# Attention and routed experts on one core: pads behind the eighth load, attention's copy on ScalarE, the choice of experts in two slots

### What is the reference?

```python
xn = _layernorm(x)
Q, K, V = xn @ Wq, xn @ Wk, xn @ Wv
s = softmax(causal(Q @ K.T) / math.sqrt(64)) @ V
logits = xn @ Wg + bg
one_hot = jax.nn.one_hot(jnp.argmax(logits, axis=-1), 8)
h = gelu(jnp.einsum('td,edh->eth', xn, W1))       # 128 -> 512
y = jnp.einsum('eth,ehd->etd', h, W2)             # 512 -> 128
x = x + s * silu(jnp.einsum('etd,te->td', y, one_hot))
```

### What was edited?

SyncE loads eight items, writes the pads, and loads the items nine to thirteen behind them. ScalarE copies the attention's product out of PSUM, at the end of slot b+2, for all batches but 4 to 7; VectorE keeps those, in slot b+3. The choice of experts is cut: its first four operations stay in the slot before a group's last, the rest moves to the group's last slot. W1's scale is formed in slot 12, where it was slot 10; its high part goes as half an expert in each of the slots 13 to 28, where it was an expert in every second slot from 11; the low parts are in the slots 20 to 29 but 23 and 27, where they were in every second slot from 12. TensorE's summing of W1 stays in slot 10.

```diff
@@ -266,8 +266,16 @@
         def outs_of(k):
             return sum(16 if single(j) else 32 for j in range(k % RC, k + 1, RC))
 
+
+
         SUMS = 6
-        SPLIT = SUMS + 5
+        SCALES = SUMS + 6
+        HALVES = SCALES + 1
+        LOWS = (20, 21, 22, 24, 25, 26, 28, 29)
+
+
+        def on_scalar(b):
+            return b + 2 not in range(SUMS, SUMS + 4)
 
         @block.sync
         def _(sp):
@@ -309,7 +317,7 @@
 
             sp.wait_ge(table_ready, 1)
             rows_are_there(range(0, COUNTED))
-            for k in range(EARLY):
+            for k in range(RC):
                 load_item(k)
 
 
@@ -319,6 +327,8 @@
                                      max_val=e * REGION + TOKENS,
                                      skip_runtime_bounds_check_because="an expert has at most all tokens")
                 sp.dma_start(rows_at(end), pads).then_inc(pads_sent, 16)
+            for k in range(RC, EARLY):
+                load_item(k)
             sp.wait_ge(void_sent, 16)
             sp.wait_ge(pads_sent, 16 * E)
             rows_are_there(range(COUNTED, B))
@@ -475,12 +485,17 @@
                 act.activation(w1_lo[:, q, :], w1_all[:, es, :].rearrange("p e h -> p (e h)"), ACT.Abs,
                                accum_out=w_sum[:, q:q + 1]).then_inc(w_summed, 1)
 
-            def w1_hi_of(e):
-                if e == 0:
+            def att_out(b):
+                act.wait_ge(att_done, b + 1)
+                act.copy(rows[:, 2 * b:2 * b + 2, AT:SUM + 1],
+                         ATB[:, 0:2 * (D + 1)].rearrange("p (h d) -> p h d", h=2)).then_inc(att_ready, 1)
+
+            def w1_hi_of(e, q):
+                if e == 0 and q == 0:
                     act.wait_ge(scale_ready, 1)
-                act.activation(w1_hi[:, :, e * P:(e + 1) * P],
-                               w1_all[:, e, :].rearrange("p (c m) -> p c m", c=HC), ACT.Copy,
-                               scale=w_scale[:, 0:1]).then_inc(hi_ready, 1)
+                act.activation(w1_hi[:, 2 * q:2 * q + 2, e * P:(e + 1) * P],
+                               w1_all[:, e, 2 * q * P:2 * (q + 1) * P].rearrange("p (c m) -> p c m", c=2),
+                               ACT.Copy, scale=w_scale[:, 0:1]).then_inc(hi_ready, 1)
 
             def gelu(k):
                 s = k % 2
@@ -518,8 +533,10 @@
                     softmax(s)
                 if SUMS <= s < SUMS + 4:
                     sum_w1(s - SUMS)
-                if s - SPLIT in range(0, 2 * E, 2):
-                    w1_hi_of((s - SPLIT) // 2)
+                if 0 <= s - 2 < B and on_scalar(s - 2):
+                    att_out(s - 2)
+                if s - HALVES in range(2 * E):
+                    w1_hi_of((s - HALVES) // 2, (s - HALVES) % 2)
 
             for i, s in enumerate(SLOT):
                 if s is not None:
@@ -575,19 +592,13 @@
                 n = 2 * len(RT[g])
                 return view[:, g % 2, 0:E * (n + 1)].rearrange("p (e n) -> p e n", e=E)
 
-            def count(g):
-
+            def choose(g):
 
                 n = 2 * len(RT[g])
                 s = RT[g][0] % VR
                 shape = [P, n, E]
                 lg, top = logits[:, 0:n, :], best[:, 0:n]
-                ib, k = is_best[:, 0:n, :], key[:, 0:n]
-                c = table(chosen, g)
-                if g == 0:
-                    dve.tensor_copy(c[:, :, 0], base_f[:, :])
-                else:
-                    dve.tensor_copy(c[:, :, 0], table(running, g - 1)[:, :, 2 * len(RT[g - 1])])
+                ib = is_best[:, 0:n, :]
                 dve.wait_ge(v_ready, RT[g][-1] + 1)
                 then(dve.tensor_tensor(
                     lg, v[:, s:s + n // 2, :, 0:E].rearrange("p b h e -> p (b h) e"),
@@ -595,6 +606,18 @@
                 then(dve.tensor_reduce(top, lg, AX.X, ALU.max))
                 then(dve.tensor_tensor(ib, lg, top[:, :, None].broadcast_to(shape), ALU.is_ge))
                 then(dve.tensor_tensor(ib, ib, first_key[:, None, :].broadcast_to(shape), ALU.mult))
+
+            def count(g):
+
+
+                n = 2 * len(RT[g])
+                shape = [P, n, E]
+                ib, k = is_best[:, 0:n, :], key[:, 0:n]
+                c = table(chosen, g)
+                if g == 0:
+                    dve.tensor_copy(c[:, :, 0], base_f[:, :])
+                else:
+                    dve.tensor_copy(c[:, :, 0], table(running, g - 1)[:, :, 2 * len(RT[g - 1])])
                 then(dve.tensor_reduce(k, ib, AX.X, ALU.max))
                 then(dve.tensor_tensor(c[:, :, 1:n + 1].rearrange("p e n -> p n e"),
                                        first_key[:, None, :].broadcast_to(shape),
@@ -633,7 +656,7 @@
             def w1_lo_of(e):
                 if e == 0:
                     dve.wait_ge(scale_ready, 1)
-                dve.wait_ge(hi_ready, e + 1)
+                dve.wait_ge(hi_ready, 2 * (e + 1))
                 dve.scalar_tensor_tensor(w1_lo[:, :, e * P:(e + 1) * P],
                                          w1_all[:, e, :].rearrange("p (c m) -> p c m", c=HC),
                                          w_scale[:, 0:1], w1_hi[:, :, e * P:(e + 1) * P], ALU.mult,
@@ -774,7 +797,7 @@
                 last.then_inc(out_ready, 1)
 
             def slot(s):
-                if 0 <= s - 3 < B:
+                if 0 <= s - 3 < B and not on_scalar(s - 3):
                     att_out(s - 3)
                 if 0 <= s + 4 < B:
                     normalise(s + 4)
@@ -794,8 +817,10 @@
                         if g == 0:
                             dve.wait_ge(w_loaded, 80)
                             dve.wait_ge(consts_ready, 5)
+                        choose(g)
+                    if s == RT[g][-1]:
                         count(g)
-                if s == SUMS + 4:
+                if s == SCALES:
                     w_scales()
                 if s == COUNTED:
                     full_pairs()
@@ -803,8 +828,8 @@
                     take_pairs()
                 if s == COUNTED + 3:
                     name_pairs()
-                if s - SPLIT in range(1, 2 * E, 2):
-                    w1_lo_of((s - SPLIT) // 2)
+                if s in LOWS:
+                    w1_lo_of(LOWS.index(s))
                 if 0 <= s < B:
                     max_of(s)
                 for g in range(5, len(LN)):
@@ -904,7 +929,7 @@
                     pe.wait_ge(placed, g)
                 if RT[g][0] == COUNTED:
                     pe.wait_ge(ends_read, 1)
-                if RT[g][0] <= SUMS + 4 <= RT[g][-1]:
+                if RT[g][0] <= SCALES <= RT[g][-1]:
                     pe.wait_ge(scale_ready, 1)
                 c, r = (t[:, g % 2, 0:E * (n + 1)].rearrange("p (e n) -> p e n", e=E)[:, :, 1:n + 1]
                         for t in (chosen, running))
```

### Where does the old version spend its time?

The page is one execution under the profiler, slowest core; times in us unless marked ns, Lnnn a source line. Parts: engine busy times, 40 slices in busy tenths (PEclk is TensorE's granted clock), DMA queues, the critical chain, the costliest instruction groups (busy, mean ns, idle before and its releaser), DMA issues.

```text
span 257.8 us, 6050 instructions
## 1 busy us (share of the span) xinstructions
PE 219.8 (85%) x1783; PEld 203.8 (79%) x1783; DVE 180.0 (70%) x765; ACT 139.0 (54%) x323; POOL 154.4 (60%) x196
## 2 busy tenths in 40 slices
PE   0798999898989899888998990799999999999900
PEld 0587989797979798778987990699999999999900
DVE  4999797889899985726997660266666666666610
ACT  1376779686867678573554551055555555544400
POOL 7734767678787577734777552236666655566630
PEclk9999999999999999999999999599999999999975
DMA  5999964232424469923364795934455565666300
GB/s 148 294 273 349 307 216 161 75 144 104 155 95 153 155 206 377 338 72 118 61 218 133 237 335 158 309 94 124 135 161 156 162 168 159 178 180 193 108 0 0
DMA packets 33854, 45.19 MB, mean 175 GB/s; under 512 B 3979, under 2 KB 27791, under 8 KB 33824
## 3 DMA queue, kind: packets, MB, share of 16 engines
q1 hardware_dynamic: 26736, 27.82, 37.3%
q0 software_dynamic: 6368, 16.85, 18.1%
q10 hardware_dynamic: 720, 0.14, 0.3%
HBM read 24.39 MB, written 20.86 MB: 176 GB/s over the span
## 4 chain that ended last, share of the span: by engine, by line
PE 53%; DVE 23%; DMA 7%; issue 4%; SPq 4%; ACT 3%; POOL 1%; POOLq 1%
PE bank L979 17%; PE bank L961 4%; PE bank L962 4%; PE bank L963 4%; PE bank L881 3%; DVE rows L550 3%; PE bank L858 2%; PE bank L953 2%; DMA rows<-in_L_attn_X_dram 2%; PE bank L942 2%; PE bank L893 2%; PE bank L873 2%; PE bank L867 2%; SPq L318 2%; PE bank L895 2%
## 5 line engine op out<-in xcount | busy, mean ns | idle before, releaser
L413 POOL DMA_INDIRECT out_dram<-rows x71 | 69.3, 976 | 54.8 <-DVE rows L771 41.1
L401 POOL DMA_INDIRECT sorted_rows<-rows,place x64 | 63.6, 994 | 24.1 <-issue 15.6
L979 PE MATMUL bank<-w_sb,hidden 128*128 x568 | 71.4, 279 | 0.0
L979 PEld LDWEIGHTS bank<-w_sb,hidden 128*128 128x128 f32 x568 | 68.2, 196 | 0.1
L494 ACT ACTIVATE hidden<-bank,h_scale 128x512 f32<-128x512 f32 x64 | 42.9, 687 | 12.7 <-PE bank L963 12.6
L502 ACT ACTIVATE tanh_y<-bank 128x256 f32<-128x256 f32 (+1 forms) x39 | 14.2, 365 | 55.1 <-PE bank L979 55.1
L961 PE MATMUL bank<-xs_hi,w_hi 128*128 128x256 f16 x128 | 34.9, 273 | 1.2 <-DVE xs_lo L750 1.0
L963 PE MATMUL bank<-xs_hi,w_lo 128*128 128x256 f16 x128 | 34.9, 273 | 0.0
L962 PE MATMUL bank<-xs_lo,w_hi 128*128 128x256 f16 x128 | 34.9, 273 | 0.0
L759 DVE SCALAR_TENSOR_TENSOR y_gate<-tanh_y,bank 128x256 f32<-128x256 f32 (+1 forms) x39 | 15.5, 397 | 26.6 <-ACT tanh_y L502 26.3
L747 DVE TENSOR_SCALAR xs_hi<-bank 128x256 f16<-128x256 f32 x32 | 13.6, 423 | 20.9 <-PE bank L942 20.9
(11 more groups left out here) (160 smaller groups left out, 443.2 us busy)
## 6 DMA issues: line engine op xcount, KB each, us to landing
rows<-sorted_rows SPq DMA_DIRECT2D x32, 386.0 KB, 3.7
sorted_rows<-pad_row SPq DMA_DIRECT2D x9, 386.0 KB, 4.8
rows<-in_L_attn_X_dram SPq DMA_DIRECT2D x6, 512.0 KB, 7.2
w_all<-in_L_ffn_W_dram SPq DMA_DIRECT2D x1, 2048.0 KB, 11.6
w_sb<-in_L_ffn_W_dram SPq DMA_DIRECT2D x4, 512.0 KB, 10.4
rows<-in_L_ffn_W_dram SPq DMA_DIRECT2D x7, 256.0 KB, 3.2
rows<-sorted_rows SPq DMA_DIRECT2D x7, 193.0 KB, 2.5
out_dram<-rows POOLq DMA_INDIRECT x71, 3.3
```

Source lines behind the costliest of these rows:

```text
L401: pool.indirect_dma_start(out=buf[:, :], in_=rows[:, t, :], in_offset=None, out_offset=bass.IndirectOffsetOnAxis(ap=place[:, t:t + 1], axi ...
L413: pool.indirect_dma_start(out=out_rows, in_=tile_in[:, k % RC, h, 0:D], in_offset=None, out_offset=bass.IndirectOffsetOnAxis(ap=tile_in[:, ...
L979: last = pe.matmul(DOWN[s][:, h * D:(h + 1) * D], own_h, w2_sb[:, c, bass.ds(own[k], D)], start=(c == 0), stop=(c == HC - 1))
```

### What were the times without the change?

| | us |
|---|---|
| median of 3 runs | 263.5 |
| lowest, highest | 259.76, 264.17 |
| the profiled execution | 259.56 |
| its span in the profile | 257.8 |
| TensorE matmuls busy | 219.8 (85%) |
| VectorE busy | 180.0 (70%) |
| ScalarE busy | 139.0 (54%) |
| GpSimd busy | 154.4 (60%) |

### What was expected?

The prediction named two limits: SyncE's load queue between attention and the expert stage, and, in attention, VectorE's work, with ScalarE idling for its maxima. It summed 263.5 - 9 - 2.5 = 252 us, range 246 to 257.5.

### Did it help?

| | before | after |
|---|---|---|
| median (4 runs each, before measured again) | 263.03 us | 244.78 us |
| lowest, highest | 259.76, 264.17 | 242.79, 245.52 |
| the profiled execution | 259.56 | 244.43 |
| its span | 257.8 | 242.7 |
| TensorE matmuls busy | 219.8 (85%) | 218.1 (90%) |

The account below looks back on a forecast made before the run.

Parts of the forecast that it names:

- the stall: TensorE near 155 to 163 us, behind pads queued after the thirteenth load; with slow items after it, said to cost 10.0 us.
- 1 us given back by loads that meet the pads: Loads and outputs sharing the rings with early pads take back 1 us; the ninth item's load was said to fit barely.
- Attention, said to give 2.5 us: Moving VectorE's 0.42 us copy to ScalarE in 28 of 32 slots gives 2.5 us, not 12; ScalarE's idle time nearly used up.
- one number: The 2.5 us for attention, which also includes smoothing the choice of experts; W1's parts were said to keep their total work.
- the other two terms: The stall's 10.0 us, and the 1 us taken back for loads and outputs that share the rings with the pads.

### Why was the prediction right about the pads and too low about attention?

The main cause of the measured gain is the place of the pads in SyncE's queue. With that edit alone the kernel took 250.73 us against 261.52 before, 10.8 us less, and with everything but that edit 252.88 us: the stall, 10.9 us there, was back in full. Second comes attention's copy: added to the pads' edit it brought the kernel to 245.51 us, a ratio to before of 0.9404 where the pads alone gave 0.9576.

- **The stall, said to cost 10.0 us.** Right. The prediction read it as an order and not as a transfer: the pads' row numbers are there 28 us before the first pad goes out, but SyncE works its list in order and stands at a load that needs an output to land. Thirteenth to fifteenth transpose took 16.70 us before and 6.63 after, 10.07 less. Before, the fourteenth transpose came 8.2 us late (11.50 against a pace of 3.31), and the fifteenth a further 1.9 (5.20): from 163 to 168.3 us the granted clock read 0.64, so that part of this stretch ran at the lower of the clock's levels, 1.2 GHz, after TensorE had stood idle for 8 us. After, from 132 to 165 us, TensorE has no idle time and the clock reads 1.00.
- **1 us given back by loads that meet the pads.** Wrong place. The ninth load goes out at 125.42 us, and the transposes of the eighth and ninth items come 3.67 and 4.27 us behind their forerunners, as before (3.72 and 4.29). 1.2 us were given back at the other end: the last item's load waits for an earlier output to land. The chain of waits of the kernel after, near its end:

```profile
217.73 4.76 DMA out_dram<-rows
...
222.94 2.51 DMA rows<-sorted_rows
...
225.49 0.33 PE bank L967
```

  An output takes 4.76 us to land, the load behind it 2.51, and the transposes of the last two items come 2.01 and 2.62 us behind their forerunners, where before they came after 1.90, which is 0.8 of the 1.2 us; the rest lies behind the last of them, with 3.22 us from it to the last matmuls against 2.83. It goes with the pads' early place. From the fifteenth item's transpose to the last matmuls both kernels with the pads late, the one before and the full change with the pads put back, took 75.7 us, and TensorE waited for no load behind 170 us. The six kernels with the pads early took 76.4 to 77.5 us, and in each TensorE waited 0.4 to 1.1 us for loads near the end. Whether the early pads do this, or the stall's absence, which leaves outputs less time to land, no run here separates.
- **Attention, said to give 2.5 us.** This step failed, by its size: attention became 6.0 us shorter, and the thirteen items behind it 1.5 more. The 1.5 us go with the copy too: with it on VectorE the thirteen items took 44.8 to 45.2 us in three kernels, TensorE waiting 1.8 to 2.0 us for it, and with it on ScalarE 42.6 to 43.3 us in five. The prediction's reason was that ScalarE's idle time would be nearly used up and that TensorE had little left to gain. ScalarE did fill up, from 45.6 to 57.2 us of the 63 between 45 and 108, but it did not become the limit. And TensorE had 5.72 us of idle time between 22 and 100 us, which could be read before the change; there it gained all of it. The prediction went by averages, and the idle time lay in one slot in four, which lasted 3.7 to 4.2 us while most of the others lasted 2.77. In that slot VectorE masked the scores last, behind a group's count and, in four of the seven, a low part of W1; TensorE waited for the exponentials behind the mask, seven times and 5.6 us in all. With VectorE relieved of the copy it came to the mask earlier.
- **Which part of the change shortened attention.** The prediction left that inside one number. Alone, beside the pads, the copy took 4.1 us off attention (91.74 to 87.61). Put back alone it cost 2.8, W1's old schedule put back alone 2.2, and the uncut choice 0.4. These do not add up to 6.0 in either order, since the copy and W1's schedule in part relieve the same slots. Of W1's 2.2 us 1.7 lie in one slot, of 4.58 against 2.86 us, behind the forming of W1's scale, and no more than 0.7 us can be the high and low parts'; no run put the scale back alone. The cut of the choice does almost nothing: it removes a wait of 0.8 us near the start of attention and brings one of 1.23. By the time of whole kernels only the copy stands apart: with it put back alone the ratio to before is 0.9474 (0.9439 to 0.9509), while the intervals with W1's schedule put back (0.9398 to 0.9523) and with the choice uncut (0.9251 to 0.9358) overlap that of the full change (0.9328 to 0.9423). What W1's schedule and the cut are worth rests on the traces.
- **Total.** 252 us was forecast, range 246 to 257.5. The median of 244.78 lies 1.2 us under the range; the ratio of 0.9376, on the 263.5 us that the forecast started from, makes 247.1 us, inside it. By the two profiled executions the gain is 15.1 us where 11.5 were forecast: attention and the items behind it gave 5.0 us more than their term, the late first scores took 1.2 of that back, and the other two terms came out within 0.3. Of the rest of the distance from 252, 3.1 us separate the medians and stand in no trace, and 0.5 us came with the kernel before being measured again.

The Trainium skill, page "Perfetto Trace Analysis", section "Optimizing Scalar/DVE Operations", says that work which either engine can do may be moved to ScalarE where VectorE is saturated. The traces agree, with a qualification in numbers: VectorE was busy for 69.3 of the 78 us between 22 and 100, and the move paid although it left ScalarE busier than VectorE (71.1 against 65.0 us).

What stays open: why TensorE's matmuls ahead of the first scores took about twice as long in this execution, which put the first scores 1.2 us later, at a granted clock that reads 1.00 in both; and what made that late output take 4.76 us to land. Neither was tried.

### What carries over to other kernels?

Look at a queue as a list: a transfer whose data have long been ready can stand behind a wait that has nothing to do with it, and moving it ahead of the wait was here worth the whole stall, plus the slow clock behind it, since the transfers it then met had slack. For a pipeline of slots, do not judge an engine by its busy share; list the spacing of the slots, and where one in four is long, take work out of that slot's chain on whichever engine ends it. Before calling the matmul engine full, subtract: its idle time in the stretch, here 5.7 us, says roughly what the other engines' relief can give, here 6.0 us in attention. It is no strict bound, as three transposes behind a wait took 0.55 us and else 0.33.

### What did the runs show of the hardware?

The same copy of 128x258 values out of PSUM took a mean of 417 ns on VectorE before and 373 ns on ScalarE after, between 45 and 108 us, so the move cost ScalarE less than it saved VectorE, by these means. The Trainium skill, page "VectorE: DVE Perf Modes", section "The TRN2 errata — SBUF-src ops pay a fixed extra latency per instruction", has cycle counts for it that give an estimate of 394 ns and 358 ns; the order agrees, and both means are 4 to 6% longer, though the median of ScalarE's 28 copies is 360 ns. Eight blocks of pads of 386 KB each, issued from 112 to 122 us beside the last rows' scatter, made TensorE wait for no load between 100 and 165 us, although the DMA engines' mean share from 104 to 132 us was 0.87, where it was 0.43 before.
